# Sixteen unread bfloat16 matmuls a unit in the gated cross stage of a two-layer Flamingo kernel

## What was changed

On TensorE alone, a helper that issues n bfloat16 matmuls of 512 columns into `bank[7]`, with operands that are already on the chip; nothing reads the result. `bank[7]` is not used by the cross stage. Eight run ahead of `c_y(u, s, 0)` in the iterations u = -1 to 6, and eight behind `c_xt(u + 2, s)` in the iterations u = -2 to 5. They have no semaphores.

```diff
+            def idle_work(n):
+
+                for _ in range(n):
+                    mm(bank[7][:], onb[:], rbias[:, 1:2, :].to_broadcast([P, 4, D]), start=True, stop=True)
+
             def it_c(u, s):
                 this, nxt = has(u, U4), has(u + 1, U4)
                 if nxt:
                     c_s(u + 1, 1 - s)
                     c_own(u + 1, 1 - s)
+                    idle_work(8)
                 if this:
                     c_y(u, s, 0)
                 if has(u + 2, U4):
                     c_xt(u + 2, s)
+                    idle_work(8)
                 if nxt:
                     c_mt(u + 1)
                 if this:
```

## What the kernel has to compute

```python
def _L1_xattn_ref(encoder_hc, decoder_hq, w_sim, b_sim, W_qv, b_qv):
    d = encoder_hc.shape[-1]
    w1, w2, w3 = (w_sim[:d], w_sim[d:2 * d], w_sim[2 * d:])
    Sim = (encoder_hc @ w1)[:, :, None] + (decoder_hq @ w2)[:, None, :] + jnp.einsum('bid,bjd->bij', encoder_hc * w3, decoder_hq) + b_sim[0]
    A = jax.nn.softmax(Sim, axis=2)
    hq_hat = jnp.einsum('bij,bjd->bid', A, decoder_hq)
    Batt = jax.nn.softmax(jnp.max(Sim, axis=2), axis=1)
    hc_bar = jnp.einsum('bi,bid->bd', Batt, encoder_hc)[:, None, :]
    hc_hat = jnp.broadcast_to(hc_bar, encoder_hc.shape)
    feats = jnp.concatenate([encoder_hc, hq_hat, encoder_hc * hq_hat, encoder_hc * hc_hat], axis=-1)
    return feats @ W_qv + b_qv
...
    x = x + jnp.tanh(g_xattn[0]) * _L0_xattn_ref(_layernorm(x), ctx_1024, ctx_1024, ...)
    x = x + jnp.tanh(g_ffn[0]) * _L0_ffn_ref(_layernorm(x), ...)
    x = x + jnp.tanh(g_xattn[1]) * _L1_xattn_ref(_layernorm(x), ctx_1024, ...)
    x = x + jnp.tanh(g_ffn[1]) * _L1_ffn_ref(_layernorm(x), ...)
```

## Where the time went without the edit

| what | value |
|---|---|
| time, median of 3 runs | 623.53 us (622.15 to 628.59) |
| time of the profiled execution | 627.05 us |
| its span | 625.2 us |
| TensorE busy, whole span | 496.1 us (79%) |
| VectorE / ScalarE / GpSimd busy | 409.5 / 309.6 / 253.2 us |
| mean granted clock, whole span | 0.904 |
| granted clock, 400 to 440 us | 0.50 |
| granted clock, 459 to 465.5 us | 0.51 |
| granted clock, 465.5 to 474 us | 1.00 |
| granted clock, 510 to 530 us | 1.00 |

### One profiled run, no edit

The page is one execution under the profiler, slowest core; times in us unless marked ns, Lnnn a source line. Parts: engine busy times, 40 slices in busy tenths (PEclk is TensorE's granted clock), DMA queues, the critical chain, the costliest instruction groups (busy, mean ns, idle before and its releaser), DMA issues.

```text
span 625.2 us, 15300 instructions
## 1 busy us (share of the span) xinstructions
PE 496.1 (79%) x4352; PEld 401.0 (64%) x4353; DVE 409.5 (65%) x1647; ACT 309.6 (50%) x751; POOL 253.2 (40%) x376
## 2 busy tenths in 40 slices
PE   0689899999899985149999999122978879699997
PEld 0357666776666765138878888011867668699997
DVE  4766788877788887525555555135667675588874
ACT  1357766667666772025555565012433435155553
POOL 3500144443344455703333333577777831321220
PEclk9989999999999997559999999755778889689999
DMA  8400001000101200112222224111223210000111
GB/s 262 184 9 11 18 27 32 33 29 25 34 25 34 68 20 26 55 51 81 84 83 77 84 84 134 44 45 43 80 72 102 72 34 1 1 10 26 34 31 38
DMA packets 37225, 34.44 MB, mean 55 GB/s; under 512 B 5954, under 2 KB 32322, under 8 KB 36932
## 3 DMA queue, kind: packets, MB, share of 16 engines
q1 hardware_dynamic: 30180, 20.60, 10.8%
q0 software_dynamic: 6432, 13.12, 6.6%
q10 hardware_dynamic: 576, 0.26, 0.2%
HBM read 21.90 MB, written 12.06 MB: 54 GB/s over the span
## 4 chain that ended last, share of the span: by engine, by line
PE 52%; POOL 16%; issue 13%; DVE 8%; ACT 8%; SPq 1%; DMA 1%; POOLq 0%; DVEq 0%; ACTq 0%
PE bank L1193 12%; POOL yg L437 10%; PE bank L1223 9%; PE bank L1373 5%; PE bank L1501 5%; ACT Kb L503 4%; PE bank L1361 3%; PE bank L1363 3%; PE bank L1362 3%; PE bank L1439 3%; ACT QT L501 2%; DVE Pr L744 2%; POOL ln L414 2%; POOL sent L426 2%; PE bank L1488 1%
## 5 line engine op out<-in xcount | busy, mean ns | idle before, releaser
L426 POOL DMA_INDIRECT sent<-xr,rowu x64 | 62.7, 980 | 90.3 <-DVE rowu L847 75.5
L1223 PE MATMUL bank<-Kb,QT 128*64 128x256 f32 x512 | 73.7, 412 | 23.5 <-ACT Kb L503 22.3
L456 POOL DMA_DIRECT2D done<-yb x72 | 38.8, 539 | 91.1 <-DVE yb L985 90.6
L437 POOL DMA_INDIRECT yg<-done,gidx x64 | 64.2, 1003 | 24.1 <-issue 17.8
L1193 PE MATMUL bank<-cst,xn 128*128 128x128 f32 x96 | 19.7, 324 | 55.2 <-DVE xn L718 55.2
L740 DVE TENSOR_REDUCE mx<-bank 128x8 f32<-128x512 f32 x64 | 44.2, 690 | 27.1 <-PE bank L1223 26.6
L1223 PEld LDWEIGHTS bank<-Kb,QT 128*64 128x64 f32 x512 | 32.8, 142 | 45.3 <-issue 21.8
L979 DVE TENSOR_TENSOR act<-sil,bank 128x256 f32<-128x256 f32 x72 | 30.3, 421 | 43.3 <-ACT sil L565 42.3
L1193 PEld LDWEIGHTS bank<-cst,xn 128*128 128x128 f32 x96 | 13.1, 164 | 59.0 <-issue 36.3
L509 ACT ACTIVATE Pr<-Pr 128x512 f32<-128x512 f32 x64 | 36.8, 623 | 27.5 <-DVE Pr L744 27.5
L411 POOL TENSOR_TENSOR ve<-mv,half 128x4 f32<-128x4 f32 (+1 forms) x40 | 9.4, 236 | 94.2 <-DVE mv L707 94.0
(11 more groups left out here) (217 smaller groups left out, 1351.1 us busy)
## 6 DMA issues: line engine op xcount, KB each, us to landing
xb<-sent SPq DMA_DIRECT2D x72, 64.0 KB, 1.7
done<-yb POOLq DMA_DIRECT2D x72, 64.0 KB, 1.9
xs<-x_dram SPq DMA_DIRECT2D x4, 512.0 KB, 7.6
cT<-ctx_t_dram SPq DMA_DIRECT2D x16, 128.0 KB, 2.1
f0w_s<-f_w_dram SPq DMA_DIRECT2D x1, 2048.0 KB, 9.9
cT<-ctx_t_dram SPq DMA_DIRECT2D x8, 256.0 KB, 3.1
ctk<-ctx_tok_dram SPq DMA_DIRECT2D x8, 256.0 KB, 3.6
out_dram<-xs SPq DMA_DIRECT2D x8, 256.0 KB, 2.3
```

Source lines behind the costliest of these rows:

```text
L426: nc.gpsimd.indirect_dma_start(sent, bass.IndirectOffsetOnAxis(ap=rowu[:, s, 2 * k + c:2 * k + c + 1], axis=0), xr[:, s, c, :], None).then ...
L437: nc.gpsimd.indirect_dma_start(yg[:, s, j, :], None, done, bass.IndirectOffsetOnAxis(ap=gidx[:, s, j:j + 1], axis=0)).then_inc(back_s[s], 16)
L456: pool.dma_start(done[bass.ds(i * (4 * P) + k * P, P), :], yb[:, k, :]).then_inc(st_b[k], 16)
L1223: last = mm(bank[g % 2][L * b:L * (b + 1), 256 * p:256 * (p + 1)], QT[:, s, g, t:t + L], Kb[:, s, :, t:t + L], start=True, stop=True)
```

## Forecast, written ahead of the run

The prediction took GpSimd to bound the gated cross stage up to about 502 us and mostly TensorE from there. Start and middle summed to zero and the tail to 4.5 us slower, giving 628 us, range 622 to 636.

## Timing with the edit

Slower: a run takes 1.5% more time than it did.

With the sixteen matmuls the kernel took 635.09 us (median of 10 runs, 633.46 to 637.34), the kernel before 626.6 us (median of 10, 622.15 to 628.59; the first three had given 623.53). The ratio of the means is 1.0149, 95% interval 1.0121 to 1.0177: slower by 1.5% (8.5 us by the medians). The profiled execution spans 634.3 us against 625.2, 9.1 us more.

A forecast was written before the change was run, and what follows sets the result against it.

The forecast's parts named there:

- within 1%: Whole kernel: time within 1% of the kernel before, given a chance of 0.56.
- GpSimd binds the middle, and a full clock buys nothing there: Cross stage up to about 502 us: GpSimd's 14.3 us a unit hides TensorE's 8.1 us, so the clock buys nothing.
- The clock stays full once the gap is filled: TensorE in the cross stage: with the gap cut from 3.18 to about 1.3 us, the clock was expected to stay full.
- The start costs about 1 us, for unit 0's hc, and nets to zero against a stall that goes away: Start, clock still at half: unit 0's hc about 1 us later, offset by about 1 us from a gather stall; sum zero.
- A stall of about 1 us in the gathers goes away: GpSimd's gathers up to 502 us: the clock gains about 1 us from a single stall, and nothing else there.
- The tail costs 4.5 us: From the unit at 503 us: 1.6 us of clock gained, 1.8, 0.7, 1.8 and 1.8 us paid; 4.5 us slower.
- The strongest other side, 637 us by a clock that keeps falling: Clock falls in each remaining gap, eight matmuls cost 3.4 us, four or five units lose 2 us each; over 1% slower: 0.36.

## Review

### Why the prediction was right in its range and wrong in its likeliest case

The prediction gave 628 us, 622 to 636, and "within 1%" as the likeliest outcome. The kernel took 635.1 us against 626.6, ratio 1.0149. That the range held, with 0.9 us to spare, is in part luck, since the sum behind it missed 4.6 us at the start. The main cause of the loss: TensorE runs its steps in a fixed order, and at both ends of the cross stage, where the others wait for it, it had to pass the added matmuls first. In the traces the stage lost 4.6 us up to unit 3's transposes and 4.3 us behind unit 6's. With them left only in the first iterations the kernel took 630.1 us (ratio 1.0074), only in the last ones 631.7 us (ratio 1.011), only in the loop between, where half of them stand, 625.2 us (ratio 0.998). Narrowed from 512 to 8 columns, in full number and in the same places, it took 626.7 us (1.0027).

**GpSimd binds the middle, and a full clock buys nothing there: right.** From unit 3's to unit 6's transposes the stretch took 42.9 us at a granted clock of 1.00, for 43.6 us at 0.85 before, and 42.5 us at 0.84 in the kernel in which only one block of eight was left, behind unit 1's transposes. Eight gathers and two rstd steps a unit set it, and the clock of TensorE made no difference to it that shows.

**The clock stays full once the gap is filled: right.** TensorE's waits for xn of 2 to 3 us became 1.0 us, and the clock in the middle was 1.00.

**The start costs about 1 us, for unit 0's hc, and nets to zero against a stall that goes away: this is the step that failed.** Unit 0's hc, behind whose copy on VectorE the moments stand, came 2.2 us late relative to unit 1's transposes (its copy starts at 441.11, 8.56 us behind them, before, and at 445.03, 10.71 us behind them, after), unit 2's transposes 4.4 us late, unit 3's 4.6 us, and at unit 6's 3.9 us were left. TensorE reached unit 2's transposes without a wait in both kernels, so the 4.4 us up to there are its own; GpSimd then carried the delay on. Two things were missing from the sum.

First, the start has three blocks on TensorE's path, not one: behind unit 1's transposes (3.4 us at half clock, of which waits that were there before took some), ahead of the first output (about 2.1 us) and behind unit 2's transposes (1.7 us). The sum priced the first and stopped.

Second, it took GpSimd as bound by itself, with no look at how much later its input may come. These are VectorE's moments (`mv`) for units 2 and 3 and the rstd step on GpSimd (`ve`) that takes them up, first before, then after:

```profile
441.29 0.38 DVE L707 BATCH_NORM_AGGREGATE mv<-stat 128x2 f32<-128x6 f32 x4
442.18 0.72 POOL L411 TENSOR_TENSOR ve<-mv,half 128x4 f32<-128x4 f32 x1
452.76 0.38 DVE L707 BATCH_NORM_AGGREGATE mv<-stat 128x2 f32<-128x6 f32 x4
455.80 0.21 POOL L411 TENSOR_TENSOR ve<-mv,half 128x4 f32<-128x4 f32 x1
```

```profile
445.21 0.38 DVE L707 BATCH_NORM_AGGREGATE mv<-stat 128x2 f32<-128x6 f32 x4
445.67 0.55 POOL L411 TENSOR_TENSOR ve<-mv,half 128x4 f32<-128x4 f32 x1 [1.05 <-DVE mv L707]
460.70 0.38 DVE L707 BATCH_NORM_AGGREGATE mv<-stat 128x2 f32<-128x6 f32 x4
461.17 0.55 POOL L411 TENSOR_TENSOR ve<-mv,half 128x4 f32<-128x4 f32 x1 [2.01 <-DVE mv L707]
```

Before, the moments had been ready for 0.5 us at unit 2 (441.67 to 442.18) and for 2.7 us at unit 3 (453.14 to 455.80). In the changed kernel GpSimd waits for both, 1.05 and 2.01 us. With two gathers of 1.3 us for 0.94 and slower rstd steps, its gathers then run 4.3 us late: the second one of the loop's first iteration starts 32.1 us behind unit 1's transposes, for 27.8 before. With only the blocks of the first iterations left, the two waits came to 3.0 us and that gather was late by the same 4.3 us.

The second wait takes the blocks together: unit 1's hc came 6.2 us late behind unit 1's transposes with all of them, but 2.7 us with the one block behind unit 1's transposes alone, and then GpSimd waited only once. That block alone delayed unit 3 by 2.1 us, of which nothing was left at the end of the stage in its trace (ratio 1.0013, 0.9984 to 1.0042), while all the blocks of the start cost 3.2 us in the trace. The two blocks directly ahead of TensorE's wait of 7 to 9 us for unit 1's xn cost nothing that shows (1.0014, 0.9983 to 1.0046).

**A stall of about 1 us in the gathers goes away: wrong, a small term.** This was the term that was to pay for the start. The 1.15 us before the second gather of the loop's first iteration, at 459.24 us before, are in the changed kernel at 465.29 us, with the same length, and they are 1.15 us in every other kernel of this case too. They do not hang on TensorE.

**The tail costs 4.5 us: right in size.** From unit 6's transposes to the last addition the stretch went from 35.04 to 39.32 us, 4.3 us more. Unit 6's transposes to the next scores took 7.79 us before (510.68 less 502.89) and 7.96 after (516.52 less 508.56): the clock's gain and the block's cost cancel, as the sum had it. From unit 6's to unit 7's transposes it was 0.9 us more in all, and behind unit 7's 3.4 us, which is two blocks at 1.7 to 1.8 us. With the blocks of the tail alone, 4.1 us.

**The strongest other side, 637 us by a clock that keeps falling: near in time, wrong in mechanism.** The loss came with the clock at 1.00 in the middle.

So the sum was 4.5 us where the stage lost 8.2: the tail as priced (4.3), and 4.6 us at the start that stood at zero, less 0.7 us in the middle whose cause is open. Moreover the 628 us were counted from 623.53; with more runs the kernel before stands at 626.6, so 3.1 of the 7.1 us between forecast and result are the starting point.

### What to carry to other kernels

Idle time of an engine can take extra work only where its wait comes after the place of the work in program order; on the other side of the wait the same instructions lie in front of everyone who waits for the result, and they cost time as soon as these have no time to spare. Before a part of a pipeline is called bound by another engine, read how early that engine's input is ready: here it was 0.5 us at the first unit of the start and 2.7 us at the next, and the added work at the start used up both. And a higher granted clock is worth something only where TensorE is last: with GpSimd last, the same stretch took 42.9 us at 1.00 and 42.5 us at 0.84.

### What was not expected of the hardware

The last output product of the stage, 33 matmuls with nothing of the change near it, took 5.8 us up to the last addition, at a granted clock of 0.70 to 0.72, in the kernel before, in the changed one and in four of the experiments. In the kernel with blocks in the loop only (iterations 1 to 4) and in the one with the narrow blocks it took 4.1 us, at 1.00. In all eight TensorE had stood still for 1.59 us just ahead of it, waiting for VectorE's `ehq`, after at least 10 us without a wait. What decides between the two was not settled.

Single executions of one and the same kernel differ in this way too. Of the 44 runs of the kernel before beside the experiments, 30 had a mean granted clock of 0.904 to 0.907 and took 625.8 to 628.7 us, and 14 had 0.909 to 0.915 and took 622.0 to 625.8 us. The profiled one is of the first kind (0.904).

So the difference of 1.6 us is as large as what some of the experiments look for, and a sum of parts from single traces is no better than that. The three parts add up to 4.5 us in their traces, and the full change shows 8.2. Taken by stretches they fit better: 4.3 us at the start in the kernel with the start's blocks, 4.1 us at the tail in the one with the tail's, and -0.6 us in the middle in the one with the loop's make 7.8 us. What separates the 4.5 from the 7.8 us is nearly all in stretches without their own blocks: the 1.6 us of the last output product at full clock, and the middle of the two kernels without a block there, shorter by 1.1 and 0.7 us.
